# Another order of TensorE's stages in a recommendation kernel: 12 stages per tile for 15

### What is the reference?

```python
fm_first_order = first_tables[f_idx, idx] * Xv
emb = second_tables[f_idx, idx] * Xv[:, :, None]
sum_emb = jnp.sum(emb, axis=1)
sum_sq = sum_emb * sum_emb
sq_sum = jnp.sum(emb * emb, axis=1)
fm_second_order = 0.5 * (sum_sq - sq_sum)
title_emb = jnp.sum(title_table[title_feature] * title_value[:, :, None], axis=1)
video_emb = video_feature @ video_W.T + video_b
deep_emb = jnp.concatenate([emb.reshape(B, F * E), title_emb, video_emb], axis=1)
x = jax.nn.relu(deep_emb @ W1 + b1)
x = jax.nn.relu(x @ W2 + b2)
total = jnp.sum(fm_first_order, axis=1) + jnp.sum(fm_second_order, axis=1) + jnp.sum(x, axis=1) + bias[0]
```

### What does the change do?

TensorE's stages per tile of samples were: products 0, fold, first part of lookup 0, products 1, transposes, rest of lookup 0, first layer, products 2, lookup 1, products 3, second layer, lookup 2, half of the title, lookup 3, other half of the title. They become: products 0, second layer of the tile before, fold, lookup 0, transposes, products 1, first layer, products 2, lookup 1, products 3, lookups 2 and 3, title. Lookup 2 writes its candidates into the bank `pt0` instead of `pf`. VectorE and ScalarE issue their parts in an order that goes with it, and the loops over tiles of VectorE, ScalarE and GpSimd are written out (TensorE's stays a loop). The number of gathers and of matmuls is the same.

```diff
-        pcand = pf[:, 0:CW]
+        cand_p = [pf[:, 0:CW], pf[:, 0:CW], pt[0][:].rearrange("p k n -> p (k n)")[:, 0:CW], pf[:, 0:CW]]
...
-        share_pt = [pf[:].rearrange("p (m n) -> p m n", n=P),
-                    pw[:, BANKS - 1, :].rearrange("p (m n) -> p m n", n=P), pt[1], pt[0]]
+        share_pt = [pw[:, b, :].rearrange("p (m n) -> p m n", n=P) for b in (BANKS - 1, BANKS - 2)] + [pt[1], pt[0]]
...
-            for t in range(2):
+            for t in range(TILES - 1):
                 pool.wait_ge(index_ready, t + 1)
                 for f in gathered_of(t):
-                    gather(t, f, gathered[t])
-            with pool.Fori(0, len(SP_TILES)) as v:
-                for n in range(4):
-
-                    pool.wait_ge(index_ready, 4 * v + n + 3)
-
-                    pool.sem_inc(gathers_begun, 1)
-                    for f in pooled_of(n + 2):
-                        gather(n % 2, f, gathered[n % 2])
-            pool.wait_ge(index_ready, TILES - 1)
-            for f in range(G):
-                gather(0, f, gathered[0])
+                    gather(t % 2, f, gathered[t % 2])
...
             def last_fields():
 
                 t, s = TILES - 1, 1
-                dve.wait_ge(looked_up, looked_up_ahead(t) + OWN)
                 dve.wait_ge(squared, t + 1)
                 dve.wait_ge(value_moved, TILES)
                 for n, (a, b) in enumerate(SHARES):
                     f, g = a * FPB, min(b * FPB, F)
+                    if n == 1:
+
+                        look_up(t, s, OWN - 2)
+                        dve.wait_ge(looked_up, looked_up_ahead(t) + OWN)
+                    if n == 2:
+                        second_bias(t - 1, ph2, h2_summed, t)
...
-            def tile(u, s, arrived=None):
-                t = 2 * u + s
-                fields(u, s, prepared=True, arrived=arrived)
+            def tile(t):
+                u, s = t // 2, t % 2
+                fields(t, s, prepared=(t + 2 < TILES))
                 one_hots(u + s, 1 - s, [2])
+                own_one_hots(t + 1, 1 - s, 2)
                 look_up(t + 1, 1 - s, 0)
-                own_one_hots(t + 1, 1 - s, 2)
-                if s == 0:
-                    words(u + 1)
                 one_hots(u + s, 1 - s, [3])
                 if s == 0:
                     spread_words(u + 1)
+                elif u + 2 < PAIRS:
+                    words(u + 2)
+                own_one_hots(t + 1, 1 - s, 3)
                 look_up(t + 1, 1 - s, 1)
-                own_one_hots(t + 1, 1 - s, 3)
-                second_bias(t, ph2, h2_summed, t + 1)
                 one_hots(u + 1, s, [0])
                 look_up(t + 1, 1 - s, 2)
                 dve.wait_ge(q_loaded[s], 16 * (u + 1 + s))
                 own_one_hots(t + 2, s, 0)
                 one_hots(u + 1, s, [1])
                 look_up(t + 1, 1 - s, 3)
+                second_bias(t, ph2, h2_summed, t + 1)
...
+            def second_layer(t, s):
+
+                pe.wait_ge(h1_ready, t + 1)
+                if 2 in own_of(t + 1):
+
+                    pe.wait_ge(picked_ready, looked_up_ahead(t + 1) + 4)
+                for k in range(KH):
+                    last = nc.tensor.matmul(ph2, h1[s][:, k, :], w2_sb[:, k, :], start=(k == 0), stop=(k == KH - 1))
+                last.then_inc(h2_summed, 1)
+
             def tile(u, s):
...
                     products(t + 1, 0)
+                    second_layer(t - 1, 1 - s)
                     fold_title(t)
-                    candidates(t + 1, 0, A_STAGES[0])
-                    products(t + 1, 1)
+                    candidates(t + 1, 0)
...
                 if not ahead:
-                    candidates(t + 1, 0, A_STAGES[1])
+                    products(t + 1, 1)
...
                 products(t + 1, 3)
-                pe.wait_ge(h1_ready, t + 1)
-                for k in range(KH):
-                    last = nc.tensor.matmul(ph2, h1[s][:, k, :], w2_sb[:, k, :], start=(k == 0), stop=(k == KH - 1))
-                last.then_inc(h2_summed, 1)
-                if 2 in own:
-                    candidates(t + 1, 2, range(JS))
+                for k in (2, 3):
+                    if k in own:
+                        candidates(t + 1, k)
                 title(t + 1, TITLE_STAGES[0])
-                if 3 in own:
-                    candidates(t + 1, 3, range(JS))
+                if before_last:
+
+                    share_transposes(0)
                 title(t + 1, TITLE_STAGES[1])
                 if before_last:
-                    share_transposes(0)
                     share_transposes(1)
+                    second_layer(t, s)
```

More of the change, by code:

```diff
@@ L81 @@
 USES = [SLOT_OF[:n + 1].count(SLOT_OF[n]) for n in range(len(PIECES))]
-A_STAGES = [range(0, 4), range(4, JS)]
 RING = 2
@@ L106, in gathered_of, with gathered_into @@
 def gathered_of(t):
-    return [f for f in range(F) if f < G or f - G not in own_of(t)]
-def pooled_of(t):
-    return [f for f in range(G) if not (t in SP_TILES and f == SP_FIELD)]
+    return [f for f in range(F) if (f < G or f - G not in own_of(t)) and not (t in SP_TILES and f == SP_FIELD)]
+def gathered_into(t):
+    return sum(len(gathered_of(n)) for n in range(t % 2, t + 1, 2))
 def build(nc, table, own_table, own_index, title_table, field_index, field_value, title_index, title_value, video_t, video_wt,
@@ L307, in build @@
         looked_up = sem("looked_up")
-        gathers_begun = sem("gathers_begun")
         sp_loaded = sem("sp_loaded")
@@ L423, in _ @@
                 reload_q(t + 3, 1 - t % 2)
-                if t % 2 == 0 and t // 2 + 2 < PAIRS:
-                    reload_words(t // 2 + 2)
+                if t == 0:
+                    reload_words(2)
+                elif t % 2 == 1 and (t + 5) // 2 < PAIRS:
+                    reload_words((t + 5) // 2)
                 if t // 4 < len(SP_TILES):
@@ L529, in spread_words @@
                 dve.wait_ge(word_step, 5 * p + 4)
-                if not isinstance(p, int) or p > 0:
+                if p > 0:
                     dve.wait_ge(hots_ready, 2 * p * CHUNKS)
@@ L618, in look_up @@
                                                ocand[s][:, k:k + 1],
-                                               pcand.rearrange("p (c e) -> p c e", e=EA), ALU.is_equal,
+                                               cand_p[k].rearrange("p (c e) -> p c e", e=EA), ALU.is_equal,
                                                ALU.mult).then_inc(picked_ready, 1)
@@ L625, in second_bias @@
             def second_bias(t, sums, summed, count):
-                if isinstance(t, int) and t == 0:
+                if t == 0:
                     dve.wait_ge(weights_loaded, WEIGHTS)
@@ L631, in second_bias, with fields @@
                 nc.vector.tensor_tensor(h2[:], b2_sb[:], sums, ALU.add).then_inc(h2_biased, 1)
-            def extra_of(s):
-                return sum(len(gathered_of(n)) - G for n in range(s, 2, 2))
-            def fields(u, s, prepared, arrived=None):
-                t = 2 * u + s
-                dve.wait_ge(gathered[s], G * 16 * u + (G + extra_of(s)) * 16 if arrived is None else arrived)
-                if not isinstance(t, int) or t > 0:
+            def fields(t, s, prepared):
+                dve.wait_ge(gathered[s], 16 * gathered_into(t))
+                if t in SP_TILES:
+                    dve.wait_ge(rows_taken, SP_TILES.index(t) + 1)
+                if t > 0:
                     dve.wait_ge(looked_up, looked_up_ahead(t + 1) + 1)
@@ L744, in first_tile @@
                 split(EARLY + 8, EARLY + 10)
-                second_bias(0, ph2, h2_summed, 1)
                 one_hots(1, 0, [0])
@@ L752, in first_tile @@
                 split(EARLY + 13, EARLY + 14)
+                second_bias(0, ph2, h2_summed, 1)
             first_tile()
[L755 to L764, removed]
+            for t in range(1, TILES - 2):
+                tile(t)
+            fields(TILES - 2, 0, prepared=False)
             one_hots(PAIRS - 1, 1, [2])
+            own_one_hots(TILES - 1, 1, 2)
             look_up(TILES - 1, 1, 0)
-            own_one_hots(TILES - 1, 1, 2)
             one_hots(PAIRS - 1, 1, [3])
-            for k in range(1, OWN - 1):
-                look_up(TILES - 1, 1, k)
-            second_bias(TILES - 2, ph2, h2_summed, TILES - 1)
+            look_up(TILES - 1, 1, 1)
             last_fields()
@@ L822, in fold_title, with candidates @@
                                  stop=True).then_inc(title_folded, 1)
-            def candidates(t, k, js):
+            def candidates(t, k):
                 hot = q_hot[k % 2]
[L828 to L838, removed]
+                pe.wait_ge(q_hot_ready[k], turn(t, k))
+                if isinstance(t, int) and t == FROM[k]:
+                    pe.wait_ge(rest_ready, (k + 1) * JS)
+                if k == 2:
+                    pe.wait_ge(h1_ready, t)
+                else:
+                    pe.wait_ge(picked_ready, looked_up_ahead(t) + (0, 1, 1, 2)[k] + 1)
```

(59 more changed lines are left out.)

### What does the profiler show before the change?

How to read it: one execution, slowest core, us unless ns; L and a number is a source line. 1 busy time by engine, 2 the same in 40 slices (tenths; PEclk the granted TensorE clock), 3 DMA queues, 4 the chain that set the end, 5 groups by cost and what they waited for, 6 DMA issues and landing times.

```text
span 461.6 us, 15013 instructions
## 1 busy us (share of the span) xinstructions
PE 430.3 (93%) x5606; PEld 369.9 (80%) x5606; DVE 375.1 (81%) x636; ACT 243.0 (53%) x544; POOL 338.7 (73%) x360
## 2 busy tenths in 40 slices
PE   0688687999999999999999999999999999999997
PEld 0357666889898888989888898988989898898976
DVE  6989788598987899699986899868987989868632
ACT  1776756437283653718365372846627184562823
POOL 5776777777777777777777777777777777777771
PEclk9998987999999999999999999999999999999999
DMA  6977441111111111111111111110110111011110
GB/s 201 347 192 196 118 100 15 25 19 15 38 17 28 14 24 27 14 27 13 37 15 18 20 15 37 13 26 14 15 36 13 25 15 25 13 13 14 17 15 5
DMA packets 25031, 21.14 MB, mean 46 GB/s; under 512 B 9502, under 2 KB 23844, under 8 KB 24868
## 3 DMA queue, kind: packets, MB, share of 16 engines
q1 hardware_dynamic: 13236, 14.53, 10.3%
q0 software_dynamic: 11392, 6.04, 10.1%
q10 hardware_dynamic: 368, 0.16, 0.2%
HBM read 20.67 MB, written 0.02 MB: 45 GB/s over the span
## 4 chain that ended last, share of the span: by engine, by line
POOL 59%; issue 20%; PE 18%; DMA 1%; DVE 0%; ACT 0%; POOLq 0%; DVEq 0%; ACTq 0%
POOL rows L437 59%; PE pt L889 4%; PE pf L835 4%; PE pf L836 3%; PE pt L813 2%; PE pw L855 2%; PE pt L898 1%; PE pw L801 1%; PE pt L879 1%; DMA rows<-in_table,fslot 1%; DMA findex<-in_field_index 0%; PE pf L930 0%; ACT xt L1044 0%; DVE scaled L647 0%; PE pt L821 0%
## 5 line engine op out<-in xcount | busy, mean ns | idle before, releaser
L437 POOL DMA_INDIRECT rows<-in_table,fslot x356 | 338.5, 951 | 113.5 <-issue 110.1
L835 PE MATMUL pf<-own_high,q_hot 128*128 128x462 f32 x399 | 158.4, 397 | 1.0 <-DVE q_hot L607 1.0
L836 PE MATMUL pf<-own_rest,q_hot 128*128 128x462 f32 x399 | 150.0, 376 | 0.0
L992 ACT ACTIVATE weight<-pw 128x784 f32<-128x784 f32 x128 | 106.2, 865 | 33.5 <-PE pw L801 32.7
L889 PEld LDWEIGHTS pt<-xt,w_sb 128*128 128x128 f32 x840 | 97.9, 193 | 2.7 <-ACT xt L1066 0.8
L889 PE MATMUL pt<-xt,w_sb 128*128 128x128 f32 x840 | 99.0, 278 | 0.8 <-ACT xt L1066 0.5
L835 PEld LDWEIGHTS pf<-own_high,q_hot 128*128 128x128 f32 x399 | 76.0, 191 | 14.8 <-issue 5.2
L836 PEld LDWEIGHTS pf<-own_rest,q_hot 128*128 128x128 f32 x399 | 76.3, 191 | 7.8
L558 DVE TENSOR_TENSOR lo_hot<-lo,beside 128x2048 bf16<-128x2048 bf16 x64 | 77.6, 1213 | 0.0
L617 DVE SCALAR_TENSOR_TENSOR picked<-cand_of,ocand,pf 128x462 f32<-128x462 f32 x57 | 39.5, 694 | 43.4 <-PE pf L836 43.4
L1000 ACT ACTIVATE title_sums<-pt 128x128 f32<-128x128 f32 x16 | 4.4, 278 | 103.8 <-PE pt L813 103.8
(11 more groups left out here) (131 smaller groups left out, 312.3 us busy)
## 6 DMA issues: line engine op xcount, KB each, us to landing
sp_rows<-in_table SPq DMA_DIRECT2D x384, 0.1 KB
rows<-in_table,fslot POOLq DMA_INDIRECT x356, 2.4
piece<-in_own_table SPq DMA_DIRECT2D x10, 231.0 KB, 3.2
q_row<-q_rows SPq DMA_DIRECT2D x14, 128.0 KB, 2.9
xt<-in_own_table SPq DMA_DIRECT2D x7, 231.0 KB, 3.6
w_sb<-in_w SPq DMA_DIRECT2D x1, 1536.0 KB
h<-in_own_table SPq DMA_DIRECT2D x6, 231.0 KB, 6.7
weight<-in_video_t SPq DMA_DIRECT2D x1, 1024.0 KB, 4.9
```

The lines of the kernel that those rows point to most:

```text
L437: pool.indirect_dma_start(out=rows[s][:, f, :], out_offset=None, in_=table, in_offset=bass.IndirectOffsetOnAxis(ap=fslot[s][:, f:f + 1], a ...
L835: nc.tensor.matmul(pcand, hot[:, j, :], own_high[k][:, j, :], start=(j == 0), stop=False)
L836: last = nc.tensor.matmul(pcand, hot[:, j, :], own_rest[k][:, j, :], start=False, stop=(j == JS - 1))
L992: nc.scalar.activation(weight[:, :, first_item:first_item + n * GI].rearrange("p h (n i) -> p i h n", i=GI), pw[:, 2 * half:2 * half + 2, ...
```

### How long did it take before?

| | |
|---|---|
| time, median of 3 runs (lowest to highest) | 462.08 us (461.61 to 463.05) |
| the profiled execution, its time / its span | 463.46 / 461.6 us |
| TensorE matmul busy | 430.3 us (93%) |
| VectorE busy | 375.1 us (81%) |
| GpSimd busy | 338.7 us (73%) |
| ScalarE busy | 243.0 us (53%) |
| chain that ended last | GpSimd 59%, issue 20%, TensorE 18%, DMA 1% |

### Faster or slower?

The edit hardly moved the run time (+0.40%).

| | before | after |
|---|---|---|
| median, us (lowest to highest, 6 runs each) | 462.51 (461.50 to 463.10) | 464.77 (463.70 to 465.25) |
| ratio to before, 95% interval | | 1.0040 (1.0028 to 1.0052) |
| span of the profiled execution, us | 461.6 | 463.4 |
| last gather ends, us | 452.4 | 451.5 |
| from there to the end of the span, us | 9.2 | 11.9 |

The change made the kernel slower by 0.4%, some 2 us. The page of after: busy time of the engines, the chain that ended last (by engine), and the gathers' group.

What follows compares the result with a forecast made beforehand. GpSimd's gathers, 356 x 1.25 us, were taken to bound the kernel. Earlier TensorE work at the end (0.7 to 1.1 us) plus the written-out loop (0 to 1.6) gave 1 to 2.5 us: 460.5 us, range 458.6 to 462.4.

Steps and rivals of the forecast that it cites:

- the gathers bound the kernel: GpSimd's 356 row gathers, 1.25 us each or 445 us in all, set the time, though TensorE is busier.
- a quicker TensorE would mostly wait: Over 14 tiles, nearly all of some 7 us saved on TensorE turns into waiting for gathered rows.
- The estimate of 0.4 to 0.6 us per tile: TensorE's tiles: four to six fewer switches out of lookup matmuls, about 0.1 us each, some 7 us over 14 tiles.
- The sum: Whole kernel: the gain at the end plus that of GpSimd's written-out loop, 1 to 2.5 us faster.
- a tail of 9.2 us, which the change hardly touches: From the last gather's end at 452.4 us: 9.2 us of remaining work, left nearly unchanged.
- the 0.7 to 1.1 us to be gained in it: At the end, TensorE arrives about 1 us earlier for the last share's first-layer matmuls, gaining 0.7 to 1.1 us.
- The term for the written-out loop: GpSimd's loop: some 3 us of larger gaps between gathers, of which writing it out may remove 0 to 1.6 us.
- The way to the other side: Longer straight-line programs bring GpSimd a dozen more 0.8 us instruction gaps, time about 471 us; chance of slower 0.11.

### Why was the prediction wrong?

The main cause, outright: the change moved a wait for gathered rows ahead of work that doesn't need them. In the last full tile (tile 14) TensorE's transposes of the last tile's first share (its fields 0 to 15) now stand ahead of half of the title and of tile 14's second layer, and VectorE's lookup 2 of the last tile, which frees the second layer's bank, stands behind the scaling of that share. TensorE works in order; it stood 2.94 us, its granted clock then fell to 0.50, and the last tile's first layer began 8.9 us after the share's last gather was issued, for 6.1 before. The kernel before with only this tail had the full loss (ratio 1.0041 for the change's 1.0040). The changed kernel with only the second layer and that lookup moved ahead of the wait had none (0.9992).

- That the gathers bound the kernel (356 at 1.25 us each), and not TensorE, was right up to 369 us. From there to the end, some 90 us, the chain of work that ended last in the kernel before ran mainly through TensorE (18% of the whole chain), and the prediction passed over that. Its conclusion, that a quicker TensorE would mostly wait, held all the same: TensorE's tile became 0.2 us shorter (27.05 to 26.84 us), the chain then ran through the gathers up to one issued at 441.84 us, and with the tail mended the new order ties with the old one (ratios 0.9992 and 1.0000).
- The estimate of 0.4 to 0.6 us per tile for three stages fewer was two to three times too high. The sum took nothing from it but the last tile's part, so this cost the forecast little.
- The step that failed was "a tail of 9.2 us, which the change hardly touches", with the 0.7 to 1.1 us to be gained in it. TensorE did come earlier, as said: tile 14's transposes began at 425.44 us for 426.85. But to come earlier to a wait isn't a gain. The tail was taken as a length, and TensorE's order in it wasn't gone through against the time at which each share's rows arrive, though the diff showed the first share's transposes ahead of half the title, and the second layer at the end. The tail measured 11.9 us.
- The clock was not in the sum at all. With the wait filled by matmuls without use, and nothing moved, the clock stayed at 1.00 and the second title half took 1.64 us from its start to the next for 3.0. The ratio was 1.0023 for 1.0040, with intervals that overlap, so how much of the time is the clock's stays open; the kernel before with only the new tail lost as much, in its traced execution at a clock of 1.00.
- The term for the written-out loop, 0 to 1.6 us, rested on a misread row: the chain's "1.12 issue" at 164.26 us is no gap between gathers. GpSimd's timeline of the kernel before shows one at work there:

```profile
164.12 0.96 POOL L437 DMA_INDIRECT rows<-in_table,fslot  x1 [0.30 <-issue]
165.39 0.94 POOL L437 DMA_INDIRECT rows<-in_table,fslot  x1 [0.30 <-issue]
```

  The chain seems to have followed the loop's own instructions across it: a like piece stands one pass of that loop later, at 272.91 us, and after has none. The only long gap was 2.16 us at 39 us, and after has it too (2.25 us). From the same gather near 70 us to the last of all it is 381.2 us before (70.28 to 451.48) and 381.0 after (69.55 to 450.58): of the 0 to 1.6 us, 0.2 shows.
- The way to the other side that was named, instruction gaps on GpSimd of 0.8 us, a dozen of them, didn't come: its idle time "issue" is 110.1 us in both traces. The slower side came from another place.

After the stop of 2.94 us the changed kernel's granted clock was 0.50 from 446 to 448 us, and 1.00 again from 450 us with TensorE at work. The Trainium skill's page "TensorE: Matmul & The Clock Gate" says in "What's actually happening" that "the default state is throttled, and activity releases the throttle". The trace agrees.

What stays open: with the transposes alone moved back behind the title the ratio was 1.0071 (1.0044 to 1.0099). It isn't settled whether that is worse than the change, and of it only one execution's trace is at hand, with a clock of 0.50 under the second layer and one late gather.

### What carries over to other kernels?

Where an engine works in order, a wait for late data belongs behind all work that doesn't need the data; in the last tile, where no later work fills the hole, go through that engine's queue against the arrival time of each piece. When an engine off the path gets faster, ask where it will wait instead, what is queued behind that wait, and on TensorE what clock it comes back with. Before a gap in a chain of waits is priced, look at that engine's own timeline for the same stretch.

### What did the runs show of the hardware that was not expected?

- A stop of TensorE can cost more than its length. After 2.94 us, 50 title matmuls took 3.0 us for 1.6 at full clock, and about 1.6 us of a 5.7 us stretch were lost to the clock. After stops of 1.01 and 1.50 us, in two other kernels, the granted clock stayed at 1.00.
- One gather can land much later than the others. With the transposes alone moved back, a gather issued at 442.52 us could be used 3.9 us after its issue; in the run of the change the like gather took 2.4 us. In the DMA view from 442.5 to 446.5 us, 96 packets of gathers stand beside one packet of instructions (0.02 MB, 1.4% of the 16 DMA engines' time), and the like window of the change (441.8 to 445.8 us) holds gathers alone. That the two belong together is not shown: a third of those 96 packets had moved by 443.7 us, and the instructions moved between 444.0 and 444.3 us.
- The gathers' end moved from 450.7 to 452.4 us between the eight profiled executions, all with the same 356 gathers 1.25 us apart. That is as much as the gain that was forecast.
